# Graph attention layer: edge attributes loaded as 32x32 squares and turned by VectorE, four buffers per stage, sources from a table in SBUF

## The edit

- Edge attributes come by three DMAs for four chunks, one for each 32 columns, whose contiguous pieces are 32 floats (128 bytes) instead of 1536 bytes. They land so that VectorE's transpose of 32x32 squares gives the turned chunk in SBUF. TensorE's transposes and ScalarE's copy of them are gone. VectorE turns four chunks ahead. ScalarE's queue issues these loads in the loop, and those of the destinations, instead of SyncE's.
- Within a chunk, edge `g*128 + p` is now in partition p, group g (before: `p*4 + g`).
- Projection and queries have four PSUM banks each; the sums lie behind the projection in its banks. The buffers of the turned attributes, one-hot matrices and messages are four deep instead of two, the ring of attributes is 16 chunks instead of 8. The K/V ring stays at eight.
- All sources are loaded once at the start, cast by GpSimd, turned by TensorE and copied by VectorE into a table in SBUF; ScalarE copies four chunks' indices at a time from it, where before a DMA loaded them. To make room, buffers of the first stage lie in the rings of the loop.

```diff
-        def load_sources(engine, s, u):
...
-                engine.dma_start(src_idx[:, u:u + whole, :], src[bass.ds(s * CHUNK, whole * CHUNK)].rearrange(
-                    "(c p g) -> p c g", p=P, g=G)).then_inc(src_idx_in[u // IDX_GROUP], 16)
+        def load_edges(engine, s, g):
...
+            for edge, slot, chunks in parts:
+                for k in range(0, D, SQ):
+                    engine.dma_start(ea[k:k + SQ, slot:slot + chunks, :].rearrange("i c (b f) -> i (c b) f", f=SQ),
+                                     edge_attr[bass.ds(edge, chunks * CHUNK), k:k + SQ].rearrange(
+                                         "(b i) f -> i b f", i=SQ)).then_inc(ea_in[g], 16)
...
-                sp.dma_start(ea[:, h * HALF:h * HALF + whole, :, :], edge_attr[bass.ds(s * CHUNK, whole * CHUNK), :].rearrange(
-                    "(c p g) d -> p c g d", p=P, g=G)).then_inc(ea_in[h], 16)
...
+            sp.wait_ge(src_turned, NJ)
+            load_edges(sp, 0, 0)
+            sp.wait_ge(dst16_stored, 32)
+            load_edges(sp, EA_GROUP, 1)
             for h in range(2):
-                load_edges(h * HALF, h)
-            sp.wait_ge(dst16_stored, 32)
-            for h in range(2):
-                load_destinations(h * HALF, h)
+                load_destinations(sp, h * HALF, h)
...
+            for g in range(2, EA_RING // EA_GROUP):
+                load_edges(sp, g * EA_GROUP, g)
@@ GpSimd
+            pool.wait_ge(src_in, 32)
+            nc.gpsimd.tensor_copy(src_nat, src_nat.bitcast(I32)).then_inc(src_float, 1)
             pool.wait_ge(range_ready, 1)
...
-                        pool.wait_ge(src_idx_in[u // IDX_GROUP], (s - u) * (16 // IDX_RING) + 16)
+                    pool.wait_ge(src_copied, s + IDX_GROUP if not isinstance(s, int) else min(s + IDX_GROUP, C))
@@ TensorE
+            def turn_sources():
...
+                if b == 12:
+                    turn_sources()
...
-                    if turning:
-                        last = nc.tensor.transpose(eaT_ps[u % 2][0:D, g * P:(g + 1) * P], ea[:, u, g, :], ident[:, :])
...
+                    pe.wait_ge(ea_turned, s + 1)
+                    for g in range(G):
+                        nc.tensor.matmul(e_ps[v][:, g * D:(g + 1) * D], eaT[:, v, g * P:(g + 1) * P],
                                          w_e[:, :], start=True, stop=True)
@@ ScalarE
+            for lo, hi in ((0, NP16), (NP16, NQ)):
+                act.dma_start(src_nat[lo:hi, :].bitcast(I32), src[lo * NJ * CHUNK:hi * NJ * CHUNK].rearrange(
+                    "(q r) -> q r", q=hi - lo)).then_inc(src_in, 16)
...
-                    nc.scalar.copy(eaT[0:D, u % 2, :], eaT_ps[u % 2][0:D, :]).then_inc(eaT_copied, 1)
...
+                    if w % HALF == HALF - 1 and (not isinstance(t, int) or t + HALF + 1 < C):
+                        load_destinations(act, t + HALF + 1, w // HALF)
...
+                if u % EA_GROUP == 1 and (not isinstance(s, int) or 0 <= s and s + EA_AHEAD < C):
+                    act.wait_ge(ea_turned, s + EA_AHEAD - EA_RING + EA_GROUP)
+                    load_edges(act, s + EA_AHEAD, (u + EA_AHEAD) % EA_RING // EA_GROUP)
@@ VectorE
+                if not isinstance(s, int) or t < C:
+                    w = (u + DEPTH) % EA_RING
+                    if w % EA_GROUP == 0:
+                        landed_edges(dve, t, w)
+                    nc.vector.transpose(eaT[0:D, v, :], ea[:, w, :]).then_inc(ea_turned, 1)
```

More of the change, by code:

```diff
@@ L20 @@
 PARTS = 3
-PROJ_LAG = 2
 SUM_LAG = 5
+DEPTH = 4
+SQ = 32
 SEL = WIN * PARTS
@@ L26 @@
 HALF = RING // 2
+EA_RING = 16
+EA_GROUP = 4
+EA_AHEAD = EA_RING - 1
 IDX_RING = 16
@@ L39, in at_least, with run_steps @@
         engine.wait_ge(sem, value)
-def run_steps(engine, step, chunks, lag, round_values=None, from_round=0, unroll=RING, ahead=0):
+def run_steps(engine, step, chunks, lag, round_values=None, lead=0, unroll=RING, ahead=0):
     rounds = (chunks - 1 - ahead) // unroll
-    if from_round == 0:
-        for s in range(unroll):
-            step(s, s, None)
+    for s in range(-lead, unroll):
+        step(s, s % unroll, None)
     with engine.Fori(1, rounds) as i:
@@ L89, in gnn_kernel @@
     EPS_LN = 1e-5
-    assert NQ * NJ == FULL and FULL == C - 1 and NP * TILES == N and DUP % G == 0
+    assert NQ * NJ == FULL and FULL == C - 1 and NP * TILES == N
     BATCHES = TILES // BATCH
@@ L93, in gnn_kernel @@
     assert N_PAD < 1 << 15 and SEL <= P
-    assert CHUNK <= 512 and BATCH * max(DZ, NP) <= 512 and NQ * G <= 512 and BATCH % 2 == 0
+    assert G * D + WIN <= 512 and D % SQ == 0 and P % SQ == 0 and BATCH * max(DZ, NP) <= 512 and NQ * G <= 512 and BATCH % 2 == 0
     kv_dram = nc.dram_tensor("kv_table", (N, 2 * D), F32)
@@ L118, in gnn_kernel @@
         w_e = sb("w_e", [DA, D])
-        x_in = sb("x_in", [P, 4, BATCH, D])
-        kv_out = sb("kv_out", [P, 4, BATCH, 2 * D])
+        kv_mem = sb("kv_mem", [P, RING * G * 2 * D])
+        kv = kv_mem[:, :].rearrange("p (c g d) -> p c g d", g=G, d=2 * D)
+        x_in = kv_mem[:, 0:4 * BATCH * D].rearrange("p (u j d) -> p u j d", j=BATCH, d=D)
+        kv_out = kv_mem[:, 4 * BATCH * D:12 * BATCH * D].rearrange("p (u j d) -> p u j d", j=BATCH, d=2 * D)
+        ea_mem = sb("ea_mem", [P, EA_RING * CHUNK])
+        ea = ea_mem[0:D, :].rearrange("p (c e) -> p c e", e=CHUNK)
+        src_nat = ea_mem[0:NQ, 0:NJ * CHUNK]
+        dst16 = ea_mem[0:NQ, NJ * CHUNK:NJ * CHUNK * 3 // 2].bitcast(I16)
+        q_out = ea_mem[:, NJ * CHUNK * 3 // 2:NJ * CHUNK * 3 // 2 + 2 * BATCH * PARTS * D].bitcast(BF16).rearrange(
+            "p (u j k d) -> p u j k d", j=BATCH, k=PARTS, d=D)
         q_rest = sb("q_rest", [P, 2, BATCH, D])
-        q_out = sb("q_out", [P, 4, BATCH, PARTS, D], BF16)
         pad_rows = sb("pad_rows", [N_PAD - N, PARTS * D], BF16)
@@ L148, in gnn_kernel @@
         src_idx = sb("src_idx", [P, IDX_RING, G], I32)
-        kv = sb("kv", [P, RING, G, 2 * D])
-        eaT = sb("eaT", [DA, 2, CHUNK])
+        eaT = sb("eaT", [DA, DEPTH, CHUNK])
         away = sb("away", [SEL, CHUNK], BF16)
-        ohT = sb("ohT", [SEL, 2, CHUNK], BF16)
-        oh = sb("oh", [P, 2, G, WIN])
+        ohT = sb("ohT", [SEL, DEPTH, CHUNK], BF16)
+        oh = sb("oh", [P, DEPTH, G, WIN])
         kqe = sb("kqe", [P, G, D])
@@ L173, in gnn_kernel @@
         bank = [ctx.enter_context(nc.psum_tensor(f"bank{i}", [P, 512], F32)) for i in range(8)]
-        eaT_ps, e_ps, q_ps, sum_ps = bank[0:2], bank[2:4], bank[4:6], bank[6:8]
+        e_ps = [bank[i][:, 0:G * D] for i in range(DEPTH)]
+        sum_ps = [bank[i][0:DZ, G * D:G * D + WIN] for i in range(DEPTH)]
+        q_ps = bank[DEPTH:2 * DEPTH]
         iota_made = sem("iota_made")
@@ L183, in gnn_kernel @@
         dst_in = sem("dst_in")
+        src_in = sem("src_in")
+        src_end_in = sem("src_end_in")
+        src_float = sem("src_float")
+        src_turned = sem("src_turned")
+        src_made = sem("src_made")
         ends_in = sem("ends_in")
@@ L213, in gnn_kernel @@
         acc_zeroed = sem("acc_zeroed")
-        ea_in = [sem(f"ea_in{i}") for i in range(2)]
+        ea_in = [sem(f"ea_in{i}") for i in range(EA_RING // EA_GROUP)]
         dst_b_in = [sem(f"dst_b_in{i}") for i in range(2)]
         q_win_in = [sem(f"q_win_in{i}") for i in range(RING)]
-        src_idx_in = [sem(f"src_idx_in{i}") for i in range(IDX_RING // IDX_GROUP)]
+        src_copied = sem("src_copied")
         loads_allowed = sem("loads_allowed")
@@ L436, in further @@
                 first_edge = first_edge_of(c)
-                sp.dma_start(ea[:, 0, :, :], edge_attr[bass.ds(first_edge, CHUNK), :].rearrange(
-                    "(p g) d -> p g d", g=G)).then_inc(f_ea_in, 16)
+                for k in range(0, D, SQ):
+                    sp.dma_start(ea[k:k + SQ, 0, :].rearrange("i (b f) -> i b f", f=SQ),
+                                 edge_attr[bass.ds(first_edge, CHUNK), k:k + SQ].rearrange("(b i) f -> i b f", i=SQ)).then_inc(f_ea_in, 16)
                 sp.dma_start(dst_b[:, 0, :], dst16_dram[bass.ds(c * CHUNK, CHUNK)].rearrange(
@@ L587, in turn_destinations @@
                     at_least(pe, rel_made, j - 1)
-                    rows = dst_nat[:, j * CHUNK:(j + 1) * CHUNK].rearrange("q (p g) -> q g p", g=G)
                     for g in range(G):
-                        last = nc.tensor.transpose(bank[6 + j % 2][:, g * NQ:(g + 1) * NQ], rows[:, g, :], ident[0:NQ, 0:NQ])
+                        last = nc.tensor.transpose(bank[6 + j % 2][:, g * NQ:(g + 1) * NQ],
+                                                   dst_nat[:, j * CHUNK + g * P:j * CHUNK + (g + 1) * P], ident[0:NQ, 0:NQ])
                     last.then_inc(dst_turned, 1)
+            def turn_sources():
+                pe.wait_ge(src_float, 1)
+                for j in range(NJ):
+                    if j < 2:
+                        pe.wait_ge(rel_made, NJ)
+                    else:
+                        pe.wait_ge(src_made, j)
+                    for g in range(G):
```

(116 more changed lines are left out.)

95 lines of the change are left out of this document (33 added, 62 removed).

## The computation

```python
Q, K, V = x @ Wq + bq, x @ Wk + bk, x @ Wv + bv      # per node
Ee      = edge_attr @ We + be                        # per edge
score   = exp(clip((K[src] * Q[dst] / sqrt(12) * Ee).sum(per head), -5, 5))
wV      = segment_sum(V[src] * score, dst)
Z       = segment_sum(score, dst)
out     = layernorm(x + wV / (Z + 1e-6))
```

## Baseline

| what | us |
|---|---|
| median of 3 runs (lowest, highest) | 4251.31 (4250.12, 4251.56) |
| the profiled execution | 4246.44 |
| its span in the trace | 4244.6 |
| TensorE busy | 3439.3 (81%) |
| weight loads of TensorE busy | 3383.2 (80%) |
| GpSimd busy | 3129.5 (74%) |
| VectorE busy | 2059.3 (49%) |
| ScalarE busy | 1676.2 (39%) |

### Profiler output for the unedited kernel

The page is one execution under the profiler, slowest core; times in us unless marked ns, Lnnn a source line. Parts: engine busy times, 40 slices in busy tenths (PEclk is TensorE's granted clock), DMA queues, the critical chain, the costliest instruction groups (busy, mean ns, idle before and its releaser), DMA issues.

```text
span 4244.6 us, 72613 instructions
## 1 busy us (share of the span) xinstructions
PE 3439.3 (81%) x19972; PEld 3383.2 (80%) x19973; DVE 2059.3 (49%) x6072; ACT 1676.2 (39%) x3477; POOL 3129.5 (74%) x3274
## 2 busy tenths in 40 slices
PE   7888888788888888888888788888888888887884
PEld 7887888787888788887888788888878888887883
DVE  4644444444444444444444454444444444444446
ACT  4533343333333333433333333333333433333344
POOL 4677777777777777777777777777777777777773
PEclk8655555555555555555555555555555555555555
DMA  8555555555555555555555555555555555555553
GB/s 248 155 137 150 138 138 143 145 138 138 138 150 138 138 148 140 138 139 149 139 138 138 148 138 138 148 141 138 138 150 138 139 145 142 139 138 149 139 139 95
DMA packets 497769, 607.51 MB, mean 143 GB/s; under 512 B 256053, under 2 KB 420224, under 8 KB 497630
## 3 DMA queue, kind: packets, MB, share of 16 engines
q0 software_dynamic: 155200, 318.39, 28.7%
q1 hardware_dynamic: 233215, 281.36, 22.6%
q10 hardware_dynamic: 109330, 7.48, 1.9%
HBM read 584.51 MB, written 22.46 MB: 143 GB/s over the span
## 4 chain that ended last, share of the span: by engine, by line
POOL 64%; issue 22%; DMA 7%; DVE 3%; PE 1%; POOLq 1%; ACT 1%; DVEq 1%; SPq 0%; ACTq 0%
POOL kv L527 64%; DMA kv<-kv_table,src_idx 5%; DVE kqe L906 1%; DMA q_table<-q_out 1%; DVE msg L910 1%; POOLq L39 0%; DMA out_dram<-spare 0%; ACT spare L805 0%; DVEq L298 0%; PE bank L579 0%; POOLq L525 0%; DMA spare<-in_dst_dram 0%; PE bank L637 0%; DVE raw_score L917 0%; PE bank L651 0%
## 5 line engine op out<-in xcount | busy, mean ns | idle before, releaser
L527 POOL DMA_INDIRECT kv<-kv_table,src_idx x3224 | 3080.0, 955 | 1032.2 <-issue 964.5
L635 PE MATMUL bank<-ident,ea 128*96 128x128 f32 x3224 | 1355.8, 421 | 716.7 <-DVE kqe L906 705.6
L637 PE MATMUL bank<-w_e,eaT 97*128 97x96 f32 x6448 | 1865.0, 393 | 1.4 <-DVE kqe L906 1.4
L637 PEld LDWEIGHTS bank<-w_e,eaT 97*128 97x128 f32 x6448 | 1769.0, 334 | 1.5 <-issue 1.5
L898 DVE TENSOR_TENSOR kqe<-kv,bank 128x384 f32<-128x384 f32 x806 | 446.7, 554 | 2096.1 <-DMA kv<-kv_table,src_idx 1962.7
L635 PEld LDWEIGHTS bank<-ident,ea 128*96 128x96 f32 x3224 | 810.4, 251 | 752.3 <-issue 627.6
L651 PE MATMUL bank<-oh,msg 128*104 128x32 f32 x6448 | 1253.3, 358 | 5.7 <-DVE accT L925 5.7
L651 PEld LDWEIGHTS bank<-oh,msg 128*104 128x104 f32 x6448 | 1206.4, 292 | 5.9 <-DVE msg L910 5.9
L764 ACT ACTIVATE msg<-score 128x32 f32<-128x32 f32 x806 | 184.9, 229 | 2430.2 <-DVE score L929 1781.7
L772 ACT ACTIVATE away<-dst_b,minus_id 96x512 bf16<-96x512 int16 x806 | 581.5, 721 | 0.0
L775 ACT ACTIVATE ohT<-away 96x512 bf16<-96x512 bf16 x806 | 508.0, 630 | 25.5
(11 more groups left out here) (78 smaller groups left out, 481.0 us busy)
## 6 DMA issues: line engine op xcount, KB each, us to landing
ea<-in_edge_attr_dram SPq DMA_DIRECT2D x201, 768.0 KB, 5.2
dst_b<-dst_by_chunk SPq DMA_DIRECT2D x201, 384.0 KB
kv<-kv_table,src_idx POOLq DMA_INDIRECT x3224
q_win<-q_table SPq DMA_DIRECT2D x806, 19.9 KB
kv_table<-kv_out SPq DMA_DIRECT2D x25, 336.0 KB
q_table<-q_out SPq DMA_DIRECT2D x25, 252.0 KB
spare<-in_x_dram SPq DMA_DIRECT2D x25, 168.0 KB
out_dram<-spare SPq DMA_DIRECT2D x25, 168.0 KB
```

The lines of the kernel that those rows point to most:

```text
L527: pool.indirect_dma_start(kv[:, slot, g, :], None, kv_dram[:, :], bass.IndirectOffsetOnAxis(ap=src_idx[:, u, g:g + 1], axis=0)).then_inc(k ...
L635: last = nc.tensor.transpose(eaT_ps[u % 2][0:D, g * P:(g + 1) * P], ea[:, u, g, :], ident[:, :])
L637: nc.tensor.matmul(e_ps[v % 2][:, g * D:(g + 1) * D], eaT[:, v % 2, g * P:(g + 1) * P], w_e[:, :], start=True, stop=True)
```

## On the chip

The kernel now needs 0.64% more time.

The changed kernel takes 4278.61 us (median of 8 runs, 4274.37 to 4287.68) against 4251.58 us (8 runs, 4250.12 to 4254.27): a ratio of 1.0064, 95% interval 1.0053 to 1.0075, so 27 us or 0.6% slower. The profiled execution took 4280.15 us, its span is 4278.3 us.

A forecast was written before the change was run, and what follows sets the result against it. The prediction took GpSimd's indirect loads to bound the loop, with nothing gained there. It added 6 + 10 us at the start and took 3 us off the drain, +13 us in all: 4264 us, within 4228 to 4345.

The forecast's parts named there:

- the reason given first: Loop: GpSimd's 3224 indirect loads, 1.25 us each with issue, hold a chunk at about 5.0 us however soon TensorE is done.
- The terms of the start: Before the first message: 6 us for loading all sources plus 10 us for edge loads in 128-byte pieces, ahead of query stores.
- the load of all sources: Start, ahead of the query table's stores: 1.6 MB, about 6 us at the first slices' rate.
- the edge attributes in pieces of 128 bytes: Start, ahead of the query stores: 19 ns per piece, 15 us for the first 12288, part hidden; 10 us added.
- the sum of 16: Start: 6 us for the sources plus 10 us for the edge loads, before 3 us come off the drain.
- The DMA engines' share in the loop: Loop: 1.24 million pieces would raise it from about 53% to 75%, which still fits, with less margin.
- The drain: End of the kernel: 3 us taken off the time.
- a risk that VectorE's turning or the small pieces slow the gathers: Loop: called the heavier risk, upward; no size or chance of its own, slower overall was given 0.59.
- The other side: Start and drain: four-deep buffers and shorter TensorE step gain some 15 and 5 us, time 4231 us; faster given 0.21.

## Afterwards

### Why the prediction was right, and which of its terms were not

**The outcome** (slower, 4264 us forecast with 4228 to 4345, 4278.6 measured) came by the reason given first: GpSimd's gathers, the 3224 indirect loads of 128 K/V rows, bound the loop. Transposes with 1355.8 us of busy time were taken off TensorE and 350 us off ScalarE, yet the median gather stayed at 946 ns with 0.30 us behind it, and the last stage did not move (92.8 and 93.3 us). The size came out at twice the forecast: +13 us were expected, +27 measured.

**The main cause** of the loss is the start: the first of the eight K/V slots is free again 19 us later (GpSimd's 33rd gather begins at 154.4 us instead of 135.3), and all later gathers follow from there. With the path of the sources undone alone (their 1.6 MB load at the start, cast, turning and copies), that gather came 10.1 us earlier (the time, 1.0051 of the kernel before, does not separate from the changed kernel's 1.0064, since more gathers were long); with the edge attributes loaded in pieces of 2048 bytes instead of 128, 2.9 us earlier. About 6 us of the 19 are in what no run took away.

**The terms of the start.** The forecast had 6 us for the load of all sources and 10 us for the edge attributes in pieces of 128 bytes, whose first loads are issued ahead of the query table's stores; measured are 10.1 and 2.9. That the sum of 16 came close to 19 is luck, by errors that balance: one term too small, one too large, and the 6 us that no run separates. For the sources, only the time of 1.6 MB at the rate of the first slices was counted, not the stop of about 4.5 us in the first stage where TensorE turns them (53.64 to 58.23 us). For the pieces, 15 us instead of 5 were estimated for the first 12288, at 19 ns each. The queue that carries 1.2 million of them, and the destinations besides, spent 16.3 ns per packet (29.8% of 16 x 4278.3 us over 1250408), which takes only 2 us off the 15. The larger part of the error is what was made good: against pieces of 2048 bytes the issues ahead of the query stores took 7.5 us longer (12.0 instead of 4.5 us), but the query stores then went 4.6 us faster (47.6 instead of 52.2 us). The DMA engines' share in the loop rose from 53% to 63%, not to 75%.

**The drain.** 3 us were taken off for a shorter end; it was 0.5 us longer.

**What the sum left out.** In the loop nothing was expected of the change except a risk that VectorE's turning or the small pieces slow the gathers. The gathers did get slower, by 14 us in the profiled run and some 8 by the medians, but by neither: with pieces of 2048 bytes there were more gathers over 1000 ns (255 against 181), and of 525 gathers that began during a turn none took that long. With the turning and the small pieces kept, and only the second operand of VectorE's message product (V values times weights) moved from SBUF to PSUM, the long gathers fell to 53 and their excess over 946 ns from 39.3 to 4.9 us; the kernel went to 0.9981 of the kernel before. What holds a gather is a VectorE product or comparison with both operands in SBUF that is under way when it starts. It did so before the change as well (130 long gathers, 25.7 us); after it, the two meet more often (181, 39.3 us; 208 gathers began during the message product instead of 145). Why they meet more often is not settled: the place of the product against the gathers shifts with everything that VectorE waits for.

**The other side** (four-deep buffers bring the first message forward by 15 us) did not occur. The first message waits for the query table, not for buffers: in the changed kernel TensorE's first pick of Q rows waits for their load from that table, and the 33rd gather follows 5.5 us later.

```profile
148.88 0.48 PE L654 MATMUL bank<-q_win,ohT 96*128 96x96 bf16 x4 [5.01 <-DMA q_win<-q_table]
```

A first theory of the long gathers was wrong. Every gather in which VectorE's clamp of the scores began 0.70 us or more behind the start was long, but with another form of clamp the long gathers stayed (247 in the changed kernel, 158 in the one before).

### What to carry to other kernels

Where one engine's gathers bound the loop, as GpSimd's do here, relieving the others gave nothing; what moved the time is when that engine may first run steadily and what holds up its single instructions. Read the distribution of that engine's durations, not only the mean: 6% of the gathers, long by a common cause, held 39 us of excess here, more than the whole change cost. A coincidence in a steady loop names a whole step, not an instruction; test the candidate by changing only its operands.

### What was not expected of the hardware

- An indirect load issued by GpSimd took up to 1.34 us instead of 0.946 if a VectorE `tensor_tensor` with both operands in SBUF was under way when it started; with one operand in PSUM it did not (221 gathers, none over 1000 ns). The Trainium skill, "SBUF — State Buffer", section "Who interferes with whom", says that a DVE instruction with two SBUF inputs contends with a GpSimd instruction that reads SBUF. The traces agree: the effect is there with two inputs in SBUF and gone with one; the gather is long by what is left of VectorE's instruction, less about 0.12 us. That the gather's part concerned is the reading of its indices is inferred from its early place in the gather, not shown.
- The clamp, with one source and its result in SBUF, is held the other way round: it took 0.18 us in most steps, but each one that began between 0.43 and 0.19 us ahead of a gather's end ended within 0.02 us behind that end, the longest after 0.44 us (158 such clamps in the kernel before, 211 in the changed one). As a two-source instruction none took over 0.27 us. This is why the clamps in the long gathers, which began some 0.32 us ahead of the end, took 0.33 us: they did not lengthen the gathers, the gathers lengthened them.
- VectorE's 32x32 turning of 96x512 floats took 701 ns and did not lengthen a gather: 525 began during one, none of them took over 1000 ns.
